# Three triangle layers: two loads issued earlier, root broadcasts one step later, one unit's sigmoids ahead of its squares

## The diff under test

Only the triangle layers change, in three places. The loads of unit 14 are issued in step 58 and those of unit 15 in step 60, where they were issued in steps 60 and 61; all others stay one step ahead. Each broadcast `bc3` moves from step s to step s + 1, on TensorE from the end of the step to a place between the out-gate projection and the centering, and on VectorE from the end to the front of the step; GpSimd's adds and the last layer's stores follow the same list. The first unit's sigmoids are taken ahead of its squares.

```diff
--- before.py
+++ after.py
@@ -666,7 +666,7 @@
                 steps[root]["root3"].append(b)
                 at = max(at, root)
                 for n in blk[::2]:
-                    steps[at]["bc3"] += [n, n + 1]
+                    steps[at + 1]["bc3"] += [n, n + 1]
                     at += 2 if at < 69 else 1
             per_step = [0] * 2 + [3] * 10 + [2]
             where = [s for k, s in zip(per_step, range(30, 43)) for _ in range(k)]
@@ -678,6 +678,9 @@
             return steps
 
         STEPS = plan()
+        LOADS = [[] for _ in STEPS]
+        for n in A3:
+            LOADS[A3_STEP[n] - {14: 3, 15: 2}.get(n, 1)].append(n)
         tile_step = {t: s for s, st in enumerate(STEPS) for t in st["band"]}
 
         def band_bank(t):
@@ -752,6 +755,8 @@
                                 fill(4 + i, (l, "lgate", part - 2, i))
                     for k in st["lt"]:
                         fill(7, (l, "lt", k))
+                    for n in st["bc3"]:
+                        fill(bc3_bank(n), (l, "bc3", n))
                     for n in st["a3"]:
                         for p in range(2):
                             fill(p, (l, "c3", n, p))
@@ -784,8 +789,6 @@
                             take_square((l, "sq3", n, p))
                     for t in st["band"][1 if st["val1"] else 2:]:
                         fill(band_bank(t), (l, "band", t))
-                    for n in st["bc3"]:
-                        fill(bc3_bank(n), (l, "bc3", n))
                     for b in st["root1"]:
                         blocks += 1
                         use[l, "root1", b] = (blocks, at[l, "sq1", BLOCKS1[b][-1]] + 1)
@@ -915,7 +918,7 @@
                     for dst, name in layer_loads:
                         sp.dma_start(dst[tuple(slice(None) for _ in dst.shape)], w[f"l{l}_{name}"]).then_inc(w_loaded, 16)
                     for s, st in enumerate(STEPS):
-                        for n in STEPS[s + 1]["a3"] if s + 1 < len(STEPS) else ():
+                        for n in LOADS[s]:
                             load_out(l, n)
                         for n in st["val1"]:
                             store_right(l, n)
@@ -1081,6 +1084,14 @@
                                                  start=(i < 2), stop=True, skip_group_check=True).then_inc(var_done, 1)
                         for n in st["a3"]:
                             project(l, "og", n, w_og, 4, flip=1)
+                        for n in st["bc3"]:
+                            rows, i = rstd_rows(l, "root3", n)
+                            cg = 64 * (i % 2)
+                            b = bc3_bank(n)
+                            wait_bank(b, (l, "bc3", n))
+                            nc.tensor.matmul(bank[b][:, :], sel3[cg:cg + 64, i // 2, :], rows[cg:cg + 64, :],
+                                             start=True, stop=True).then_inc(full[b], 1)
+                        for n in st["a3"]:
                             for p in range(2):
                                 wait_bank(p, (l, "c3", n, p))
                             for p in range(2):
@@ -1124,13 +1135,6 @@
                                              start=(i < 4), stop=True, skip_group_check=True).then_inc(var_done, 1)
                         for t in st["band"][split:]:
                             band(l, t)
-                        for n in st["bc3"]:
-                            rows, i = rstd_rows(l, "root3", n)
-                            cg = 64 * (i % 2)
-                            b = bc3_bank(n)
-                            wait_bank(b, (l, "bc3", n))
-                            nc.tensor.matmul(bank[b][:, :], sel3[cg:cg + 64, i // 2, :], rows[cg:cg + 64, :],
-                                             start=True, stop=True).then_inc(full[b], 1)
 
             @block.scalar
             def _(a):
@@ -1238,7 +1242,7 @@
                             m.then_inc(free[7], 1)
                         for n in st["a3"]:
                             tables(SIGS)
-                            if n >= LATE:
+                            if n == 0 or n >= LATE:
                                 open_gates(l, n)
                             for p in range(2):
                                 q = at[l, "sq3", n, p]
@@ -1249,7 +1253,7 @@
                             if n + 1 < LATE:
                                 take_y1(l, n)
                         for n in st["a3"]:
-                            if n < LATE:
+                            if 0 < n < LATE:
                                 open_gates(l, n)
                         for n in st["gate1"]:
                             tables(SIGS)
@@ -1357,6 +1361,11 @@
                             scale_weights(l)
                         for part in st["left"]:
                             left_side(l, part)
+                        for n in st["bc3"]:
+                            b = bc3_bank(n)
+                            v.wait_ge(full[b], use[l, "bc3", n])
+                            v.wait_ge(free[2], use[l, "y1", n])
+                            nc.vector.tensor_tensor(xn_unit(n), xn_unit(n), bank[b][:, :], ALU.mult).then_inc(free[b], 1)
                         for n in st["y2"]:
                             v.wait_ge(full[3], use[l, "y2", n])
                             nc.vector.scalar_tensor_tensor(x_unit(n), bank[3][:, :], vec32[:, 2:3], x_unit(n),
@@ -1383,11 +1392,6 @@
                             normalize(l, n)
                         for t in st["band"][split:]:
                             band(l, t)
-                        for n in st["bc3"]:
-                            b = bc3_bank(n)
-                            v.wait_ge(full[b], use[l, "bc3", n])
-                            v.wait_ge(free[2], use[l, "y1", n])
-                            nc.vector.tensor_tensor(xn_unit(n), xn_unit(n), bank[b][:, :], ALU.mult).then_inc(free[b], 1)
                         for n in (STEPS[s - 1]["bc3"] if s else []) + (st["bc3"] if s == len(STEPS) - 1 else []):
                             v.wait_ge(x_done, 2 * UNITS * l + n + 1)
                             m = nc.vector.bn_stats(stats[:, n, :], x_unit(n))
```

## What the kernel has to compute

```python
def triangle(x):                      # x: group-normed input, 256 x 256 x 32
    xn = layernorm(x) * norm_scale + norm_bias
    left  = (xn @ Wl + bl) * mask * sigmoid(xn @ Wlg + blg)     # ... x 64
    right = (xn @ Wr + br) * mask * sigmoid(xn @ Wrg + brg)
    out_gate = sigmoid(xn @ Wog + bog)
    out[j, k] = sum over d in -4..4 of left[j + d, j] * right[j + d, k]
    out = (layernorm(out) * out_norm_scale + out_norm_bias) * out_gate
    return out @ Wo + bo

for layer in 0, 1, 2:
    x = x + triangle(groupnorm(x))
x = x + mamba(groupnorm(x))           # scan over the 256 rows, state of 16
```

## The kernel as it stood

| | |
|---|---|
| time, median of three | 2915.89 us |
| profiled execution | 2918.08 us, span 2916.3 us |
| busy TensorE / VectorE / ScalarE / GpSimd | 81% / 80% / 64% / 70% |
| granted TensorE clock, mean | 0.942 |
| first and last square of a banded unit (three layers) | start at 192.8 and 1192.0 us |
| ScalarE idle before these squares, ended by the centering matmul | 227.1 us |
| TensorE idle before the centering matmul, ended by a DMA of `band_out` | 83.5 us, 55 times |
| broadcast matmuls of `root3`, 192 | 259.1 to 1201.1 us |

### One profiled run, no edit

One profiled execution on the slowest core, in us unless ns is written; L12 is line 12 of the kernel. 1 busy time (PEld: TensorE's weight loads), 2 busy tenths in 40 slices (PEclk: granted clock), 3 DMA queues, 4 the chain that ended last, 5 costly groups with the idle time before them and its releaser, 6 DMA issues.

```text
span 2916.3 us, 37812 instructions
## 1 busy us (share of the span) xinstructions
PE 2360.2 (81%) x13018; PEld 741.1 (25%) x13018; DVE 2325.2 (80%) x2039; ACT 1853.9 (64%) x2534; POOL 2052.0 (70%) x1194
## 2 busy tenths in 40 slices
PE   4889878898888977478788887888878788787886
PEld 1233122441224421122222222222222222222221
DVE  5655566655565544389999999999999999999997
ACT  3624656245562434377778777777877778777773
POOL 2544244542445422269999999999999999999998
PEclk9999999999998988789999999999999999999997
DMA  4798316983159845676777767767777776767774
GB/s 162 244 328 247 106 45 211 342 275 108 52 183 343 276 136 149 134 178 169 185 176 180 188 166 187 177 175 183 174 188 172 184 178 177 189 165 188 177 176 113
DMA packets 257980, 538.30 MB, mean 185 GB/s; under 512 B 39624, under 2 KB 150992, under 8 KB 256896
## 3 DMA queue, kind: packets, MB, share of 16 engines
q1 hardware_dynamic: 230896, 469.09, 59.2%
q0 software_dynamic: 19040, 64.24, 7.5%
q10 hardware_dynamic: 7856, 2.56, 0.4%
HBM read 396.46 MB, written 139.33 MB: 184 GB/s over the span
## 4 chain that ended last, share of the span: by engine, by line
DVE 24%; issue 16%; ACT 9%; PE 7%; POOL 1%; DMA 0%; ACTq 0%; DVEq 0%; SPq 0%; POOLq 0%
DVE m_hs L473 13%; DVE m_pb L468 12%; ACT m_da L410 4%; PE m_pb L304 2%; ACT L366 1%; ACT m_act L358 1%; ACT L352 1%; PE m_py L284 1%; PE m_misc L242 1%; PE m_py L277 1%; ACT m_act L364 1%; POOL m_hs L486 1%; DMA m_dtb<-dt_rows 0%; PE m_misc L234 0%; PE m_misc L265 0%
## 5 line engine op out<-in xcount | busy, mean ns | idle before, releaser
L486 POOL TENSOR_TENSOR m_hs<-m_hs,m_cs 128x1024 f32<-128x1024 f32 x512 | 1200.4, 2359 | 130.2 <-DVE m_hs L473 80.2
L473 DVE TENSOR_TENSOR_SCAN m_hs<-m_da,m_pb 128x1024 f32<-128x1024 f32 x416 | 951.3, 2287 | 19.1 <-ACT m_da L410 4.7
L304 PE MATMUL m_pb<-m_dtx,late 64*128 64x512 f32 x1664 | 502.3, 677 | 233.7 <-DVE m_hs L473 226.2
L468 DVE TENSOR_TENSOR m_pb<-m_pb,m_bs 128x1024 f32<-128x1024 f32 x416 | 502.8, 1209 | 9.2 <-PE m_pb L304 9.0
L410 ACT ACTIVATE m_da<-m_dtb,m_a_neg 128x1020 f32<-128x1020 f32 x416 | 466.5, 1143 | 3.5 <-DMA m_dtb<-dt_rows 1.3
L1484 POOL TENSOR_TENSOR t_xc<-t_xc,big 128x512 f32<-128x512 f32 x96 | 120.2, 1270 | 333.2 <-DVE big L1390 333.0
L304 PEld LDWEIGHTS m_pb<-m_dtx,late 64*128 64x128 f32 x1664 | 155.3, 200 | 555.6 <-DVE m_hs L473 320.1
L284 PE MATMUL m_py<-m_hs,late 128*32 128x512 f32 x2048 | 277.0, 613 | 7.3 <-POOL m_hs L486 7.3
L1362 DVE SCALAR_TENSOR_TENSOR t_xc<-t_bank,t_vec,t_xc 128x512 f32<-128x512 f32 x96 | 72.0, 750 | 244.2 <-PE t_bank L1052 244.2
L1247 ACT ACTIVATE t_sq<-t_bank 128x512 f32<-128x512 f32 x192 | 106.9, 598 | 227.3 <-PE t_bank L1091 227.1
L1481 POOL TENSOR_TENSOR t_sq<-big 128x512 f32<-128x512 f32 x96 | 102.9, 1082 | 186.2 <-ACT big L1229 109.2
(11 more groups left out here) (160 smaller groups left out, 3847.0 us busy)
## 6 DMA issues: line engine op xcount, KB each, us to landing
m_dtb<-dt_rows SPq DMA_DIRECT2D x512, 512.0 KB, 5.7
late<-right_factor POOLq DMA_DIRECT2D x102, 512.0 KB, 6.2
right_factor<-t_tile SPq DMA_DIRECT2D x192, 256.0 KB, 3.9
t_tile<-band_out SPq DMA_DIRECT2D x183, 256.0 KB, 4.1
band_out<-t_vwin SPq DMA_DIRECT2D x48, 512.0 KB
band_out<-t_vwin SPq DMA_DIRECT2D x48, 480.0 KB
dt_rows<-m_dt SPq DMA_DIRECT2D x64, 256.0 KB, 4.6
t_xc<-in_x_cm SPq DMA_DIRECT2D x4, 2048.0 KB, 14.5
```

Of the source, the lines that this page charges most:

```text
L304: m = nc.tensor.matmul(pb[s % 2][:, half(n)], spread[rows, dg, :], dtx[par][rows, half(q)], start=True, stop=True)
L468: nc.vector.tensor_tensor(products, products, bs[q][:, :], ALU.mult).then_inc(u_done, 1)
L473: nc.vector.tensor_tensor_scan(hs[:, g % H_RING, :], decays, products, 0.0, ALU.mult, ALU.add).then_inc(h_ready, 1)
L486: nc.gpsimd.tensor_tensor(hs[:, g % H_RING, :], hs[:, g % H_RING, :], cs[q][:, :], ALU.mult).then_inc(hc_ready, 1)
```

## Timing with the edit

Run time stayed within half a per cent, down by 0.4%.

The kernel after the change takes 2903.43 us (median of 7 runs, 2901.11 to 2917.84), the kernel before 2917.07 us (7 runs, 2911.53 to 2921.84). The ratio is 0.996, with a 95% interval of 0.9941 to 0.9979: some 14 us faster. The profiled execution of after took 2917.84 us, the slowest of its seven, and the profiled one of before 2918.08 us. The two traces are thus equally long (spans 2916.0 and 2916.3 us): they show which waits came and went, and only the medians show the gain.

A forecast was written before the change was run, and what follows sets the result against it. TensorE was taken to pace most of the triangle layers' second half, so only its holes could give time back. Sigmoids 5 + early loads 8.5 + broadcasts 3 = 16 us, counted as 13, gave 2903 us, range 2894 to 2913.

The forecast's parts named there:

- allowance for new waits: Whole change: some of the 16 us turns into waits on ScalarE or on DMA traffic pulled together, so 13 is counted.
- early loads: Unit 14, loads issued three steps earlier: about 2 us in each of the first two layers, 4 to 5 in the third.
- larger hole at unit 14: Third layer: the queue also waits to store finished units, DMA idle is 5.68 us; 4 to 5 us of gain taken.
- Broadcasts a step later: Root broadcasts in the next step: TensorE no longer meets the root just computed, window loads go ahead; 1 us a layer, 3 in all.
- strongest way to a loss: Second projection waits for VectorE to empty its bank: 0.4 us in each of 48 broadcast steps, 19 us, time about 2919 us.
- barely moves: Triangle layers, VectorE: its order was claimed to hardly change; no time was given to it.
- tail of the first two layers: Layer's end (last root, last four broadcasts, statistics): claimed to keep its length.
- earlier window load: GpSimd issues window loads ahead of adds waiting for a broadcast; a band matmul idled 0.75 us; part of 1 us a layer.
- The first unit's sigmoids: First unit of each layer: sigmoids done during the load remove TensorE's 1.95 us idle; 1.3 to 1.9 us a layer, some 5.

## Afterwards

### Why the time was right and the account of it wrong

The forecast was 2903 us and the time is 2903.43 us. The hit is luck: the sum behind it had four terms, and one of them had the right size though partly in the wrong place, one had the wrong sign, one was nearly nothing, the last was an allowance for new waits, and the largest effect of all was missing. What made the kernel 14 us faster is that a new order of stores and loads in the third layer gained 40 to 45 us and the early loads some 8, of which the moved broadcasts took back 31 to 35.

**The main cause, which the forecast had no term for: the order of the sync queue in the third triangle layer.** There the queue both loads the next units and stores the finished ones, and it waits for GpSimd's addition before it stores. The stores follow the broadcasts' list. Moved by a step, they stand behind one more step's loads, and TensorE waits less for these. With the stores alone a step later, the kernel before took 2877.5 us instead of 2917.8: 40 us. With the stores alone put back to the old order, the kernel after took 2948.3 us instead of 2903.4: 45 us. TensorE's wait for loads, over the three layers, was 66.7 us before, 36.0 with the stores alone moved, 39.6 after, and 70.1 with the stores put back. Some 30 us of either difference are these waits. With them goes TensorE's granted clock, which is 0.90 in the third layer before and 0.95 with the stores alone moved, where the same matmuls keep it busy for 327.4 instead of 346.4 us; what ties the clock to the waits was not tried apart. The forecast did say that in the third layer the queue also waits to store finished units, but drew from it only a larger hole at unit 14 (5.68 us); it did not ask how many other units are loaded behind a store. TensorE waited for loads 17 times in that layer, 50.3 us in all.

**Broadcasts a step later: forecast 3 us gained, measured 31 to 35 us lost.** With the broadcasts put back and everything else kept, the kernel took 2868.7 us, 34.7 less than after; with stores and broadcasts moved and nothing else it took 2908.5 us, 31.0 more than with the stores alone. The gain that the forecast saw was hardly there to be had: TensorE's broadcast matmuls waited 0.5 us in all for the root, and band matmuls waited 14.2 us for windows before and 14.6 us with the broadcasts moved. Three things make up most of the loss in the traces. First, TensorE waits before the output projections until VectorE has emptied the broadcast's bank: 26.4 us in all after, 3.1 before, 3.1 with the broadcasts put back. The forecast named just this as its strongest way to a loss, and put it at 19 us in all for 48 steps, then left it out of the sum; of VectorE it said only that its order "barely moves". It did move. The statistics of a pair of units, 1.28 us, had stood behind the multiplication that TensorE waits for, and now stood ahead of it; the timeline of after, at the end of the first layer:

```profile
398.95 1.19 PE L1092 MATMUL t_bank<-t_rstd,t_sel 64*128 64x512 f32 x4
400.01 1.27 DVE L1397 BATCH_NORM_STATS2 stats<-t_xc 128x6 f32<-128x512 f32 x2
...
401.20 1.26 DVE L1368 TENSOR_TENSOR big<-big,t_bank 128x512 f32<-128x512 f32 x2
...
402.61 0.63 PE L1055 MATMUL t_bank<-t_tile,t_w_o 64*32 64x512 f32 x4 [2.48 <-DVE big L1368]
```

The broadcast has ended at 400.1, the statistics run from 400.0 to 401.3, and TensorE idles 2.48 us. The Trainium skill, "PSUM — Partial Sum Buffer", section "Engine vs sequencer instructions", says that VectorE's queue is strictly first in, first out; the trace agrees, since the multiplication waits out the statistics although its operand is there. With the statistics alone put back behind the multiplication, the kernel took 2893.0 us, 10.5 less than after, and the wait was 19.4 us. So the statistics are roughly a third of the loss. At the same place the wait is then 1.41 us:

```profile
393.90 1.18 PE L1092 MATMUL t_bank<-t_rstd,t_sel 64*128 64x512 f32 x4
395.06 1.28 DVE L1368 TENSOR_TENSOR big<-big,t_bank 128x512 f32<-128x512 f32 x2
...
396.50 0.63 PE L1055 MATMUL t_bank<-t_tile,t_w_o 64*32 64x512 f32 x4 [1.41 <-DVE big L1368]
```

The multiplication starts as the broadcast ends, and TensorE waits it out. In the kernel before, the broadcast stood at the end of the step and other work of TensorE could follow it; that its new place causes the wait that is left is read from these rows and was not tried apart. Second, the tail of the first two layers grew: from the last root to the next layer's group norm 12.5 us before, 15.6 and 16.4 after, 13.7 with the statistics put back, 12.5 with the broadcasts put back. The forecast said it would keep its length.

Third, unit 12's load comes late. In the first layer its squares follow unit 11's by 12.2 us after, 7.5 before and 7.5 with the broadcasts put back (10.0, 7.2 and 7.2 in the second layer). GpSimd, no longer held by the adds, issues two windows 2.2 us apart, and unit 12's loads, issued right behind them at 268.55, are waited for until 278.93 (timeline after):

```profile
265.27 0.67 POOL L1424 DMA_DIRECT2D late<-right_factor  x1 [0.62 <-PE t_bank L1019]
267.43 0.66 POOL L1424 DMA_DIRECT2D late<-right_factor  x1
...
268.55 1.08 SPq L889 DMA_DIRECT2D t_tile<-band_out  x2
...
278.93 2.51 PE L1102 MATMUL t_bank<-t_tile,t_center 64*64 64x512 f32 x8 [4.19 <-DMA t_tile<-band_out]
```

With the broadcasts put back, the same loads are issued at nearly the same time, the second window 8 us behind them, and TensorE waits 0.22 us:

```profile
268.36 1.65 SPq L889 DMA_DIRECT2D t_tile<-band_out  x2
...
274.95 1.65 PE L1094 MATMUL t_bank<-t_tile,t_center 64*64 64x512 f32 x8 [0.22 <-DMA t_tile<-band_out]
...
276.24 0.67 POOL L1423 DMA_DIRECT2D late<-right_factor  x1
```

This is the earlier window load that the forecast counted as a gain. That the move causes the delay is shown by putting it back; that it does so by the two windows' traffic is read from the order of the rows and was not tried.

**Early loads: forecast 8 to 9 us, measured 8.4 us alone, but elsewhere, and less of it in the whole.** With the loads alone changed the kernel took 2909.4 us instead of 2917.8 (by the interval of the ratio, 4 to 14 us). The forecast had 2 us for each of the first two layers, since ScalarE's root and table loads would hold the squares, and 4 to 5 us for the third. From unit 13's squares to unit 16's, the first two layers gained 4.0 and 4.6 us: unit 14's squares came 2.9 and 3.9 us sooner, and those of the next unit, which is loaded a step earlier as well, a further 1.0 and 0.7 us. ScalarE did hold unit 14's squares as forecast: they start as its sigmoids end. The third layer gained nothing by unit 16, because the loads of units 15 and 16 then stood behind stores, and unit 16's behind loads of weights too. The term's size was right by two errors that cancel. In the changed kernel less of it is left. The early loads and the sigmoids together are worth 8.8 us where only the stores have moved (2877.5 to 2868.7) and 5.1 us where the broadcasts have moved too (2908.5 to 2903.4), with a scatter of several microseconds in each time; and from unit 13's squares to unit 16's the first two layers of the changed kernel take 27.8 and 28.0 us, no less than the 26.8 and 27.4 of before.

**The first unit's sigmoids: forecast 5 us, about 1 us a layer left at most.** The idle that the forecast named did go: the second unit's squares follow the first's by 3.1 us instead of 5.9 in the first layer. But two units on it is nearly gone, since the next windows and loads are what TensorE then waits for (1.81 us for a window in the first layer). This was read from traces with other parts of the change in them and not timed alone.

Put together: 2918 - 8 (loads) - 40 (stores) - about 1 (sigmoids) makes 2869, beside the 2868.7 us measured with the broadcasts put back; + 35 (broadcasts) makes the 2903 of after. The forecast reached the same number as 8.5 + 5 + 3, which is 16.5 and was rounded to 16, less 3 for new waits.

### What to carry to other kernels

A list that several engines follow moves more than the operation it is named for: before moving an entry, write down for every engine and queue what now stands ahead of what. Where one queue both loads and stores, and the store waits for another engine, each load behind such a store inherits its wait; loads that are due next belong ahead of it. A change that moves the time little may be two large ones against each other, so undo its parts one at a time even when the sum came out as forecast.

### What was not expected of the hardware

Earlier loads are not free. At unit 12 of the first layer, with a window load issued some 11 us earlier (267.43 instead of 278.09), TensorE centered the unit 10.4 us after its own load was issued, where it had been 6.6 us, and the wait for that load was 4.19 us instead of 0.21.

The granted clock of TensorE moved with an edit that only reorders DMAs: 0.90 in the third layer before, 0.95 with the stores alone a step later, which made 30 us less waiting go with a layer 42 us shorter. The other way round, with the stores of the changed kernel put back, the clock went from 0.91 to 0.89, and 33 us more waiting went with a layer 35 us longer.

The same kernel's times spread more than the effect of some parts: before, 19 runs lay between 2907.18 and 2928.88 us, and the seven of after between 2901.11 and 2917.84, and the two profiled executions, 2918.08 and 2917.84 us, show no gain at all.
